# Three reorderings in the start of a fused two-layer AdaLN kernel: gates' spread, rows of the first two pairs, second modulation pair

**Profiler page.** How to read it: one execution, slowest core, us unless ns; L and a number is a source line. 1 busy time by engine, 2 the same in 40 slices (tenths; PEclk the granted TensorE clock), 3 DMA queues, 4 the chain that set the end, 5 groups by cost and what they waited for, 6 DMA issues and landing times.

```text
span 1704.3 us, 56706 instructions
## 1 busy us (share of the span) xinstructions
PE 1618.0 (95%) x24168; PEld 706.3 (41%) x24168; DVE 1479.7 (87%) x2259; ACT 1367.2 (80%) x1932; POOL 671.3 (39%) x1086
## 2 busy tenths in 40 slices
PE   7988999999999999999999999999999999999998
PEld 3754443344334443334334443334434443333335
DVE  5649988899889998899889998899989998999963
ACT  4442789988899878988899878988899888787785
POOL 2421435436443455435554365344554362102010
PEclk9999999999999999999999999999999999999999
DMA  2120201122120311112110311112110221101101
GB/s 74 52 75 18 69 28 54 32 60 62 53 63 23 94 57 55 30 43 76 58 60 19 94 43 55 46 47 78 43 57 24 70 61 41 55 24 54 36 26 35
DMA packets 83288, 87.22 MB, mean 51 GB/s; under 512 B 9452, under 2 KB 67484, under 8 KB 83036
## 3 DMA queue, kind: packets, MB, share of 16 engines
q1 hardware_dynamic: 82492, 83.07, 16.4%
q10 hardware_dynamic: 544, 0.52, 0.1%
HBM read 61.02 MB, written 21.99 MB: 49 GB/s over the span
## 4 chain that ended last, share of the span: by engine, by line
PE 61%; ACT 16%; DVE 14%; issue 4%; POOL 3%; DMA 2%; SPq 1%; ACTq 0%; POOLq 0%; DVEq 0%
PE pv_psum L812 20%; PE side_psum L537 15%; PE buffer L797 11%; ACT p L1039 11%; DVE row_max L1367 8%; PE buffer L787 7%; PE side_psum L630 2%; PE side_psum L597 1%; PE buffer L537 1%; PE pv_psum L822 1%; ACT o_sb L1048 1%; DVE st_f L1101 1%; ACT p0T L966 1%; ACT s L955 1%; POOL xn_f L1408 1%
## 5 line engine op out<-in xcount | busy, mean ns | idle before, releaser
L1367 DVE TENSOR_REDUCE row_max<-buffer 128x2 f32<-128x1024 f32 x1024 | 1219.5, 1217 | 117.7 <-PE buffer L787 105.8
L1039 ACT ACTIVATE p<-buffer 128x1024 f32<-128x1024 f32 x1024 | 1043.9, 1026 | 178.5 <-PE buffer L797 165.9
L812 PE MATMUL pv_psum<-p,v 128*9 128x256 f32 x8192 | 573.3, 381 | 4.4 <-ACT o_sb L1048 3.4
L787 PE MATMUL buffer<-k_ops,q_ops 24*128 24x512 f16 x2048 | 397.1, 385 | 29.8 <-ACT p L1039 21.7
L797 PE MATMUL buffer<-q_ops,k_ops 26*128 26x512 f16 x2048 | 396.5, 384 | 4.3 <-DVE row_max L1367 3.0
L812 PEld LDWEIGHTS pv_psum<-p,v 128*9 128x9 f32 x8192 | 154.9, 89 | 233.9 <-issue 148.6
L797 PEld LDWEIGHTS buffer<-q_ops,k_ops 26*128 26x128 f16 x2048 | 95.9, 91 | 349.6 <-issue 240.6
L787 PEld LDWEIGHTS buffer<-k_ops,q_ops 24*128 24x128 f16 x2048 | 96.0, 91 | 148.0 <-ACT p L1039 112.3
L1518 POOL TENSOR_SCALAR nm_parts<-nm 128x16 f16<-128x16 f32 x64 | 17.2, 268 | 348.5 <-DVE nm L1290 348.5
L1503 POOL TENSOR_TENSOR hm<-masks,hT_f 128x1024 f32<-128x1024 bf16 x56 | 120.0, 2148 | 63.5 <-PE side_psum L537 50.7
L537 PE MATMUL side_psum<-we,hm 128*32 128x128 f32 x3648 | 121.0, 274 | 0.0
(11 more groups left out here) (308 smaller groups left out, 1671.1 us busy)
## 6 DMA issues: line engine op xcount, KB each, us to landing
masks<-masks_rows SPq DMA_DIRECT2D x16, 1024.0 KB, 5.7
q_ops<-products SPq DMA_DIRECT2D x256, 48.0 KB
k_ops<-products SPq DMA_DIRECT2D x256, 48.0 KB
attention<-o_sb SPq DMA_DIRECT2D x248, 18.0 KB
x<-in_L_attn_inputs SPq DMA_DIRECT2D x8, 512.0 KB, 4.4
products<-q_parts SPq DMA_DIRECT2D x16, 256.0 KB, 2.2
w_sb<-in_L_ffn_W SPq DMA_DIRECT2D x16, 256.0 KB, 3.2
out<-x SPq DMA_DIRECT2D x16, 256.0 KB, 2.9
```

Of the source, the lines that this page charges most:

```text
L787: m = e.matmul(buffer[:, hh, :], q_ops[rows, slot, of, i * P:(i + 1) * P], k_ops[rows, slot, of, halves(half)[1]], start=True, stop=True)
L812: m = e.matmul(pv_psum[q:q + VW, half * QUARTER:(half + 1) * QUARTER], v1[b % 2][:, kb, 2 * hp + hh, :], p_sb[n % KEPT][:, hh, part * QUAR ...
L1039: e.activation(p_sb[n % KEPT][:, :, :], unit("exp", n)[0][:, :, :], ACT.Exp, scale=over_scale[n // (2 * PERIOD)]).then_inc(S["exp_done"], 1)
L1367: e.tensor_reduce(mx[pair % 2][:, :, i, half], unit("max", n)[0][:, :, :], axis=AX.X, op=ALU.max).then_inc(S["max_done"], 1)
```

**Starting point.**

| | before |
|---|---|
| median of three runs | 1708.97 us |
| the profiled execution | 1705.8 us |
| its span | 1704.3 us |
| TensorE busy | 1618.0 us (95%) |
| VectorE busy | 1479.7 us (87%) |
| ScalarE busy | 1367.2 us (80%) |
| GpSimd busy | 671.3 us (39%) |
| mean granted TensorE clock | 0.999 |

**Reference program.**

```python
x = L0_attn_inputs                                    # (8, 1024, 128)
mod = (_silu(L0_c) @ L0_wmod).reshape(8, 6, 1, -1)
sa, ca, ga, sb, cb, gb = (mod[:, j] for j in range(6))
ga = (2 * (ga >= 0) - 1) * jnp.maximum(jnp.abs(ga), 0.25)      # gb likewise
h = _layernorm(x) * (1 + ca) + sa
x = x + ga * _L0_attn_ref(h, Wq, Wk, Wvdown, Wvup)    # one head of 32, causal
h = _layernorm(x) * (1 + cb) + sb
x = x + gb * _L0_ffn_ref(h, Wg, bg, We, be)           # top-1 of 8 experts
mod = (_silu(L1_c) @ L1_wmod).reshape(8, 6, 1, -1)    # ca, sa, ga, cb, sb, gb of layer 1
h = _layernorm(x) * (1 + ca) + sa
x = x + ga * _L1_attn_ref(h, Wq, Wk, Wv, Wout, bout)  # 16 heads of 8, full softmax
h = _layernorm(x) * (1 + cb) + sb
x = x + gb * _L1_ffn_ref(h, W1, b1, W2, b2)           # grouped two-layer product, no activation
```

**Modification.** The spread of the gates over the partitions (`gates 0`) moves in the list from behind the first half of `g0` to behind `scores 0 0 0`. The second pair of modulation vectors of layer 0, `modulations(0, 1)`, moves from behind the gates' products to `weights_late`, and writes `pv_psum` in place of a bank of its own. For the first two pairs of heads the rows of the maxima are fetched ahead of the rows of the exponents, with a semaphore of their own; the exponents' products wait for the others.

```diff
+APART = 2
-GATE_BANK, EXPERT_ROWS_AT = 4, ("gates", 0)
+EXPERT_ROWS_AT = ("gates", 0)
 ALONE = """
-apply 0 0 1, channels 0 0 0, channels 0 0 1, g0 0 0, gates 0, g0 0 1, scores 0 0 0, scores 0 1 0, ...
+apply 0 0 1, channels 0 0 0, channels 0 0 1, g0 0 0, g0 0 1, scores 0 0 0, gates 0, scores 0 1 0, ...
     def operands(g):
-        return S[f"operands{g % SLOTS}"], 8 * GROUP * 16 * (g // SLOTS + 1)
+        return S[f"operands{g % SLOTS}"], 8 * GROUP * 16 * (g // SLOTS + 1) - (4 * GROUP * 16 if g % SLOTS < APART else 0)
+
+    def max_operands(g):
+        return (S[f"max_rows{g}"], 4 * GROUP * 16) if g < APART else operands(g)
-    def fetch_operands(queue, g, w):
+    def fetch_operands(queue, g, w, first_rows, loaded_in):
...
-                for first_row in (MAX_ROWS, EXP_ROWS):
+                for first_row in first_rows:
...
         def gate_products():
...
-            modulations(0, 1, psum[GATE_BANK])
         def weights_late():                      # TensorE
             pe.wait_ge(S["wT1"], 1)
             e.transpose(pv_psum[:, P:P + B * KC], b1_nat[:, :], ident[0:B * KC, 0:B * KC])
+            modulations(0, 1, pv_psum[:, 4 * B:])
             for pair in range(2):
                 modulations(1, pair, pv_psum)
         def max_scores(n):
-            pe.wait_ge(*operands(pair // GROUP))
+            pe.wait_ge(*max_operands(pair // GROUP))
         def exp_scores(n):
             pe.wait_ge(*maxima_in(pair))
+            pe.wait_ge(*operands(pair // GROUP))
         def gate_rows():                         # VectorE
-            modulations(0, psum[GATE_BANK], 2)
         def weights_late():                      # VectorE
             dve.wait_ge(S["b1T"], 1)
+            modulations(0, pv_psum[:, 4 * B:], 2)
         def load_operands(g):
             for w in range(2):
                 sp.wait_ge(S[f"parts{w}"], 16 * STORES * (g // GROUPS + 1))
-                fetch_operands(e, g, w)
+                if g < APART:
+                    fetch_operands(e, g, w, (MAX_ROWS,), S[f"max_rows{g}"])
+                else:
+                    fetch_operands(e, g, w, (MAX_ROWS, EXP_ROWS), S[f"operands{g % SLOTS}"])
+            if g < APART:
+                for w in range(2):
+                    fetch_operands(e, g, w, (EXP_ROWS,), S[f"operands{g}"])
```

More of the change, by code:

```diff
@@ L164 @@
     964: 3, 965: 2, 967: 2, 979: 2, 981: 1, 985: 2, 987: 1, 1004: 3, 1005: 3, 1008: 3}
-GATE_BANK, EXPERT_ROWS_AT = 4, ("gates", 0)
+EXPERT_ROWS_AT = ("gates", 0)
 GATE_AT, WEIGHTS_AT = ("channels", 0, 0, 1), (("scores", 0, 4, 0), ("scores", 0, 6, 0))
 ALONE = """
-apply 0 0 1, channels 0 0 0, channels 0 0 1, g0 0 0, gates 0, g0 0 1, scores 0 0 0, scores 0 1 0, exp0 0 0, v0 0, transpose_p 0 0 0, scores 0 2 0,
+apply 0 0 1, channels 0 0 0, channels 0 0 1, g0 0 0, g0 0 1, scores 0 0 0, gates 0, scores 0 1 0, exp0 0 0, v0 0, transpose_p 0 0 0, scores 0 2 0,
 exp0 0 1, times_v 0 0, softmax 0 0, softmax 0 1, later 0, softmax 0 2, scores 0 3 0, transpose_p 0 1 0, apply 0 0 0, exp0 0 2, softmax 0 3, stats 0 0
@@ L322 @@
 masks_out0 masks_out1 masks_in0 masks_in1 hm gexp0 gexp1 gp0 gp1 x2_0 x2_1 parts0 parts1
-max_filled max_done exp_filled exp_done pv_done pv_copied attention_out operands0 operands1 operands2 operands3
+max_filled max_done exp_filled exp_done pv_done pv_copied attention_out operands0 operands1 operands2 operands3 max_rows0 max_rows1
 nm nm_split maxima0 maxima1
@@ L510, in fetch_operands @@
                 head = DH * (2 * (p0 + of) + hh)
-                for first_row in (MAX_ROWS, EXP_ROWS):
+                for first_row in first_rows:
                     queue.dma_start((q_ops, k_ops)[w][rows_of(first_row, hh, K_MAX), slot, of, :],
-                                    products_dram[b % 2, w, :, head:head + DH, :]).then_inc(S[f"operands{slot}"], 16)
+                                    products_dram[b % 2, w, :, head:head + DH, :]).then_inc(loaded_in, 16)
     def rows_of(first_row, hh, count):
@@ L1642, in parts @@
                     sp.wait_ge(*operands(g))
+                    sp.wait_ge(*max_operands(g))
             store_parts(e, b, w, half, slice(1, None) if (b, w) == (0, 1) else slice(None))
```

**Forecast.** The prediction took one start-up chain across engines, then units keeping TensorE 95% busy, as the bound. From 1708.97 us, 1.5 - 0.5 + 1.0 = 2.0 us, up to 0.5 us more, gave 1706.7 us, range 1703.5 to 1709.2 us.

**Outcome.** Change in run time: -0.29%.

The kernel after took 1703.91 us in the median of 22 executions (1701.58 to 1709.91), beside 1708.96 us for the kernel before on the same chips, also 22 executions. The ratio is 0.9971 with a 95% interval of 0.9965 to 0.9977: 5.0 us faster, 4 to 6. The profiled execution of after took 1702.34 us with a span of 1700.8 us, 3.5 us under that of before.

What follows compares the result with a forecast made beforehand.

Steps and rivals of the forecast that it cites:

- first claim: Start-up ahead of the first unit: time won there shifts everything behind it and reaches the end whole.
- the early part: Start-up through g0, gates and the products behind: 1.5 us won, 0.5 us given back later, net gain 1.0 us.
- the earlier g0: Without the second modulation pair ahead of its transposes, g0 starts about 0.8 us sooner.
- the vanished pause: TensorE's 0.68 us wait before the gates' spread vanishes, with g0's second half and the first scores in between.
- the four products behind the pause: Products behind the gates' wait, 4.96 us on the chain: stay as work but end about 1.5 us sooner.
- the 0.5 us given back: The late modulation pair's two matmuls (four instructions) join eight that take 0.99 us on the chain, costing 0.5 us.
- The fetch: First unit: k rows come some 3 us sooner with the maxima's fetches first; VectorE's work allows about 1.0 us gain.
- The feared other side: Units between 125 and 173 us: TensorE's order waits longer, costing 5 us, about 1712.5 us; slower by over 0.2%: 0.07.

**Why the prediction was right in direction and range, and too small.**

In what follows the new start is the gates' spread behind the first scores together with the late modulation pair; the old start is that of before. Marks in the start are ScalarE's copy of the second block of attention scores (22.02 us before) and a step of GpSimd at 44.08 us before.

**Where the time came from.** The kernel became 5.0 us faster (4 to 6) because its start became shorter, by 3.0 us in the mean of the traces, with TensorE's products there running at the higher clock level (3.7 us for what took 6.86 us before), and because the first unit no longer waits for its rows (1.0 us or a little more). The units behind it carried the shift to the end: 3.17 us at the first pair's result and 3.53 us at the 63rd. The prediction's first claim, that time won ahead of the first unit reaches the end whole, held. Its total of 2.0 to 2.3 us (2.0 us is 0.12%; the 0.13% it gives belongs to 2.3 us) was less than half of the measured gain, and it gave a change within 0.2% the chance of 0.63, where 0.29% came. The time lies 0.4 us inside the faster end of its range, with a cause that the range was not made for; that is luck.

**The step that failed: the early part.** The prediction took 1.5 us for the earlier g0 and the vanished pause, took back 0.5 us for the late pair, and said that the four products behind the pause "stay as work", 4.96 us. They did not. In the trace of after, the same products ran twice as fast: eight instructions of g0's kind take 1.94 us before and half of 2.00 us after, and the gates' eight 1.93 and 1.06 us. The old row was priced as if its durations belonged to the work; they belonged to TensorE's lower clock, although the column of granted clock read 1.00 there. Between the first modulation product and the step at 44 us, four executions with the old start took 36.8 us in the mean (36.5 to 37.0) and five with the new start 33.8 us (33.0 to 35.1). The term is 3.0 us in place of 1.0 net; the 0.5 us given back was right (0.44 us). At the end, over executions at equal recorded clock, the new start is worth 2.1 us (1.5 to 2.8) without the new fetch and 3.2 us (2.4 to 4.0) on top of it.

**How much of it is clock.** In the traces of before and after about 3 us of the 4.19 us at the second scores' copy is clock. TensorE's products from g0 to the second scores take 6.86 us before (14.41 to 16.35 and 17.03 to 21.95) and 3.7 us after (13.80 to 16.02 and 16.22 to 17.71). But the clock is partly chance: with the old order and zeros in the pause ahead of the gates, the clock was up at 13.1 us, ahead of any changed instruction. Even so, that execution spent 36.47 us to the step at 44 us, of which a spell of low clock at 23 to 27 us took 1.2 us; without it 35.3 us remain, 2.3 us more than after. So of the 3.85 us between before and after at this step, one trace each, about 1.5 us is the clock and about 2.3 us is what the new order is worth where both clocks are high, since TensorE with the old order then waits 1.47 us or more for VectorE's gates. The new order is what lets the start profit from a high clock. That it also brings the clock up sooner is likely but not shown: all five executions with the new start had it up within their 16 instructions of g0, by about 15.7 us, and one of four with the old start, the others at 21 to 22 us. The Trainium skill, "TensorE: Matmul & The Clock Gate", Part 1 on the HAM clock gate, says that the moment of the rise varies from run to run and puts this at about half a microsecond; here the same products ran at the higher level at 13.1 us in one execution and at the lower one until about 22 us in another, so the measured spread is far wider.

**The fetch: right in mechanism, and near in size.** The prediction said that the rows come some 3 us sooner, and that VectorE's own work allows 1.0 us of it. The last fetch that the first unit needs was issued 4.7 us earlier, 2.8 us of it by the new order. All four executions with the rows of the maxima first had no idle time before the first reduction; the seven without waited 0.34 to 1.76 us, 0.90 us in the mean. Alone it gave a ratio of 0.9999 (0.9988 to 1.0010), and with the new start 2.0 us between two medians where zeros filled the wait at 85 us, and 4.5 us where they did not. The ratios to before put these two at 3.1 and 3.9 us, with intervals of about 2 us to either side. At equal recorded clock it is 1.0 us (0.4 to 1.7) alone, and 1.2 us (0.4 to 2.1) and 2.1 us (1.4 to 2.9) with the new start. So 1.0 us holds for the fetch alone; with the new start it may be worth up to twice that.

**Given back.** In the trace of after 1.5 us were lost at 88 to 93 us, where TensorE stands 1.86 us and the clock falls to 0.50. All three executions with the new start and no added zeros there had this loss, and two of four with the old start. Filling the wait with zeros removed it in both traces but left the median at 1703.94 us, so how much it costs a typical execution is open. Late in the program, near 1,545 and 1,670 us, further spells took 1.2 to 3.0 us each in traces with the gates moved, though not in that of after; whether they come with the change is open too.

**The traces and the medians.** The traces of before and after differ by 3.5 us, the medians by 5.0 us, since the profiled execution of before (1705.8 us) is 3.2 us under its median, and that of after (1702.34 us) 1.6 us. The other two executions with old order and old fetch bring the first result at 202.20 and 202.86 us, against 201.27 us, without one being typical for certain. The spells that make this scatter were not controlled in any experiment, but for that at 88 to 93 us. The new start with the old fetch is where this shows most: 1708.37 us in one set of eleven executions, 1705.96 us in another of twelve with zeros at 85 us. With the recorded clock held equal they are 2.1 and 2.9 us under before.

**The feared other side** (zeros placed for the old timing meeting the units at other phases, 5 us lost between 125 and 173 us) did not come: the shift went from 3.0 us at the first reduction to 3.17 us at the first pair's result.

**What to carry to other kernels.**

Before a stretch of TensorE work is taken as a fixed price, compare the duration of one instruction form with the same form elsewhere in the trace; a factor near two means that the price is the clock's, even where the clock column reads full, and that it may change with the timing. A pause that an order puts into such a stretch grows when the clock is high, so work that doesn't need the awaited result belongs in it. Effects of 1 to 3 us beside spells of low clock worth 1 us and more each can't be told from one pair of traces or of medians: line up several traces at fixed marks, look at each stretch by itself, and compare executions at equal mean granted clock.

**What was not expected of the hardware.**

- The granted clock read 1.00 from 14 to 20 us while eight products of one form took 1.93 us, as they did at a recorded 0.50 (1.94 us), against 1.06 us at the higher level.
- Twenty-one products on zeros ahead of 9.7 us, with TensorE nearly always busy from 1.5 us on, did not hold the clock up: it rose at about 21 us in one kernel, and in the other it was up by 7.5 us, had fallen again at 8.4 us and rose once more at about 15 us.
- A pause alone does not decide a fall of the clock: TensorE stood 2.07 us ahead of the transposes at 90.6 us before, with no spell behind it, and 1.86 us at the same place after, with one from 88 to 93 us. With the pause filled down to 0.88 us no spell came.
- Of 211 executions of these eleven kernels, 0.001 less of mean granted clock went with 1.15 us more time; the kernel before alone ranged from 1704.85 to 1713.3 us over 91 of them.
